# Causal attention: one small reciprocal for four distinct rows of sums, a later Gelu, and the splits of Q and K on GpSimd

### What does this kernel compute?

```python
# x: (1, 2048, 128); 16 heads, Q and K 8 wide per head, V 32 wide per head
def _L1_attn_ref(x, Wk, bk, Wv, bv, Wf, bf):
    Q = _split_heads(x, H)
    K = _split_heads(x @ Wk + bk, H)
    V = _split_heads(x @ Wv + bv, H)
    scores = einsum('bhqd,bhkd->bhqk', Q, K) + causal_mask
    attn = softmax(scores, axis=-1)
    o = einsum('bhqk,bhkd->bhqd', attn, V)
    o = o.transpose(0, 2, 1, 3).reshape(B, S, -1)
    return x + gelu(o, approximate=False) @ Wf + bf

def _L1_ffn_ref(x, w1, b1, w2, b2):
    return relu(x @ w1 + b1) @ w2 + b2

x = x + 0.5 * fp4_ffn(layernorm(x))
x = x + linear_attention_block(layernorm(x))
x = x + 0.5 * fp4_ffn(layernorm(x))
x = x + 0.5 * _L1_ffn_ref(layernorm(x))
x = x + _L1_attn_ref(layernorm(x))        # the stage of this change
x = x + 0.5 * _L1_ffn_ref(layernorm(x))
```

### What does the change do?

Three things are changed. For every group but the last, four transfers gather the four distinct rows of sums (512 values each) into a tile of 128 partitions x 16 values; one VectorE reciprocal inverts it; one transfer stores it to DRAM, and four spread it back over the 32 partitions of each head. The multiplication on GpSimd is placed four cells behind the end of its group, where it was two. The Gelu of chunks 0 to 2 is placed seven cells behind the end of its chunk, where it was three, Wf one cell after that, and the last feed-forward layer from cell 12 on, where it was 9. The split of Q and K is issued by GpSimd in place of VectorE, in four operations instead of five. The last group keeps its old way.

```diff
@@ -73,7 +73,8 @@
 EARLY_PACE = 1.1
 MAX_LEAD = 4
 
-RELU_START, RELU_TILE = 9, 4
+NORM_AT, GELU_AT = 4, 7
+RELU_START, RELU_TILE = 12, 4
 KEYS_START = {2: 9, 3: 32}
 KEYS_MARGIN = 6
 IN_SETS = ("scores", "max", "turn_max", "e_turn", "e_k", "e_v", "wf", "d_turn", "d_hidden", "d_out")
@@ -262,6 +263,7 @@
         pr = ce([RING, GP, 2, CH])
         GT = [ce([GPC, CH]), ce([GPC, CH])]
         DN = [ce([CH]), ce([CH])]
+        DG = [ce([GH * CH // P]), ce([GH * CH // P])]
         qkf = [ce([2, P]), ce([2, P])]
         qkr = [ce([2, P]), ce([2, P])]
         parts = ce([3, 2, CH], BF16)
@@ -414,14 +419,19 @@
             for g in range(MGROUPS):
                 c, end = g // GPC, GROUP_U[g + 1]
                 last = c + 1 == CHUNKS
-                for j in range(TPC):
-                    put(end + 1 + j // 2, "invert", g, j)
-                put(end + 2, "norm", g)
+                if g + 1 < MGROUPS:
+                    put(end + 2, "invert", g)
+                    put(end + 2, "store_inverse", g)
+                    put(end + 3, "spread_inverse", g)
+                    put(end + NORM_AT, "norm", g)
+                else:
+                    for j in range(TPC):
+                        put(end + 1 + j // 2, "invert_last", g, j)
                 if g % GPC == GPC - 1:
-                    put(end + 3, "gelu", c)
+                    put(end + (3 if last else GELU_AT), "gelu", c)
                     for j in range(TPC):
                         t = TPC * c + j
-                        put(end + 4 + (0 if last else j), "wf", t)
+                        put(end + (4 if last else GELU_AT + 1 + j), "wf", t)
                         first = end + (5 if last else RELU_START + RELU_TILE * j)
                         for k, name in enumerate(("f_stats", "d_norm", "d_turn", "d_hidden", "d_out", "d_add")):
                             put(first + k, name, 2 * TILES + t)
@@ -600,13 +610,37 @@
                     sp.dma_start(QS[c % 2][r:r + 2, hp, :], mp[2 * h:2 * h + 2, g % 2, :]
                                  ).then_inc(s_mq[g % 2], 16)
 
+            def gather_sums(g):
+
+                if g + 1 < MGROUPS:
+                    sp.wait_ge(s_dt, g + 1)
+                    w = GH * CH // P
+                    for h in range(GH):
+                        sp.dma_start(DG[g % 2][VD * h:VD * h + VD, :],
+                                     DN[g % 2][VD * h:VD * h + 1, :].rearrange("o (p n) -> o p n", n=w)
+                                     ).then_inc(s_dg[g % 2], 16)
+
+            def store_inverse(g):
+
+                sp.wait_ge(s_rd, g + 1)
+                sp.dma_start(scd[g % 2].rearrange("h (p n) -> (h p) n", n=GH * CH // P), DG[g % 2]
+                             ).then_inc(s_ds, 16)
+
+            def spread_inverse(g):
+
+                sp.wait_ge(s_ds, 16 * (g + 1))
+                for h in range(GH):
+                    sp.dma_start(DN[g % 2][VD * h:VD * h + VD, :], scd[g % 2, h, :].partition_broadcast(VD)
+                                 ).then_inc(s_dnb[g % 2], 16)
+
             def store(n):
                 m, t = n - TILES, tile(n)
                 if m >= TILES:
                     sp.wait_ge(s_xf, m + 1)
                     sp.dma_start(out[0, P * t:P * t + P, :], X[:, t, :]).then_inc(s_out, 16)
 
-            follow(store_parts=store_parts, load_queries=load_queries, turn_max=load_maxima, d_add=store)
+            follow(store_parts=store_parts, load_queries=load_queries, turn_max=load_maxima, d_add=store,
+                   take_d=gather_sums, store_inverse=store_inverse, spread_inverse=spread_inverse)
             sp.wait_ge(s_out, 16 * TILES)
 
         @block.gpsimd
@@ -701,14 +735,27 @@
                 pool.wait_ge(s_xe, t + 1)
                 v.tensor_tensor(X[:, t, :], X[:, t, :], xe[:, t % 2, :], ALU.add).then_inc(s_xp, 1)
 
+            def split(t):
+
+                s, c, j = t % 2, t // TPC, t % TPC
+                a = slice(P * j, P * j + P)
+                pool.wait_ge(s_xeT, t + 1)
+                pool.wait_ge(s_kpc, t + 1)
+                if j == 0 and c:
+                    pool.wait_ge(s_ptd, 48 * c)
+                me.wait(me.did(v.tensor_copy(parts[:, 0, :, a], qkf[s])))
+                me.wait(me.did(v.tensor_tensor(qkr[s], qkf[s], parts[:, 0, :, a], ALU.subtract)))
+                me.wait(me.did(v.tensor_copy(parts[:, 1, :, a], qkr[s])))
+                v.tensor_tensor(parts[:, 2, :, a], qkr[s], parts[:, 1, :, a], ALU.subtract).then_inc(s_pt, 1)
+
             def norm(g):
                 if g + 1 < MGROUPS:
                     o = GT[g // GPC % 2][:, g % GPC, :]
                     pool.wait_ge(s_ot, g + 1)
-                    pool.wait_ge(s_rd, TPC * (g + 1))
+                    pool.wait_ge(s_dnb[g % 2], 16 * GH * (g // 2 + 1))
                     v.tensor_tensor(o, o, DN[g % 2], ALU.mult).then_inc(s_on, 1)
 
-            follow(norm=norm, set_keys=set_keys, tables=tables, x_stats=x_stats, quotients=quotients,
+            follow(norm=norm, split=split, set_keys=set_keys, tables=tables, x_stats=x_stats, quotients=quotients,
                    add_stats_n=lambda t: rstd(1, t + 1, t), g=sum_k,
                    out_add=out_add, out_norm=out_norm, y_add=y_add, y_norm=y_norm,
                    add_stats_d=lambda n: rstd(4, n - TILES + 1, tile(n)), e_stats=lambda t: rstd(5, t + 1, t),
@@ -1174,24 +1221,6 @@
                     dve.wait_ge(s_xp, t - 1)
                 normed(5, t + 1, t, xe[:, t % 2, :], X[:, t, :]).then_inc(s_xe, 1)
 
-            def split(t):
-
-                s, c, j = t % 2, t // TPC, t % TPC
-                a = slice(P * j, P * j + P)
-                dve.wait_ge(s_xeT, t + 1)
-                dve.wait_ge(s_kpc, t + 1)
-                if j == 0 and c:
-                    dve.wait_ge(s_ptd, 48 * c)
-                k = me.did(v.tensor_copy(parts[:, 0, :, a], qkf[s]))
-                me.wait(k)
-                k = me.did(v.tensor_tensor(qkr[s], qkf[s], parts[:, 0, :, a], ALU.subtract))
-                me.wait(k)
-                k = me.did(v.tensor_copy(parts[:, 1, :, a], qkr[s]))
-                me.wait(k)
-                k = me.did(v.tensor_tensor(qkr[s], qkr[s], parts[:, 1, :, a], ALU.subtract))
-                me.wait(k)
-                v.tensor_copy(parts[:, 2, :, a], qkr[s]).then_inc(s_pt, 1)
-
 
             mx_n = [0]
 
@@ -1214,16 +1243,18 @@
                 me.wait(k)
                 v.tensor_tensor(MXS[:, :, :, 1], MXS[:, :, :, 0], MXH, ALU.subtract).then_inc(s_mxn, 1)
 
-            def invert(g, j):
+            def invert(g):
+                dve.wait_ge(s_dg[g % 2], 16 * GH * (g // 2 + 1))
+                v.reciprocal(DG[g % 2], DG[g % 2]).then_inc(s_rd, 1)
+
+            def invert_last(g, j):
                 q = slice(P * j, P * j + P)
                 r = DN[g % 2][:, q]
+                o = GT[g // GPC % 2][:, g % GPC, q]
                 dve.wait_ge(s_dt, g + 1)
-                v.reciprocal(r, r).then_inc(s_rd, 1)
-                if g + 1 == MGROUPS:
-                    o = GT[g // GPC % 2][:, g % GPC, q]
-                    dve.wait_ge(s_ot, g + 1)
-                    dve.wait_ge(s_rd, TPC * g + j + 1)
-                    v.tensor_tensor(o, o, r, ALU.mult).then_inc(s_onl, 1)
+                dve.wait_ge(s_ot, g + 1)
+                me.wait(me.did(v.reciprocal(r, r)))
+                v.tensor_tensor(o, o, r, ALU.mult).then_inc(s_onl, 1)
 
             def add_wf(n):
                 dve.wait_ge(s_wf, n + 1)
```

More of the change, by code:

```diff
@@ L273, in build @@
         scb = nc.dram_tensor("scr_bias", [BIAS_END // P, 3, P], BF16).ap()
+        scd = nc.dram_tensor("scr_sums", [2, GH, CH], F32).ap()
         scr = nc.dram_tensor("scr_parts", [3, 2, P, S], BF16).ap()
@@ L315, in build @@
                                                sem("last_o_normed"), sem("o_gelu"))
+        s_dg, s_ds = [sem("dn_gathered_0"), sem("dn_gathered_1")], sem("dn_inverse_stored")
+        s_dnb = [sem("dn_inverse_spread_0"), sem("dn_inverse_spread_1")]
         s_wf, s_xg = sem("wf"), sem("x_after_causal")
@@ L468, in build @@
         PLAN += causal()
-        for kind in sorted({x[0] for x in PLAN} - {"quotients", "max", "invert"}):
+        for kind in sorted({x[0] for x in PLAN} - {"quotients", "max", "invert_last"}):
             counts = [x[1] for x in PLAN if x[0] == kind and len(x) == 2]
@@ L1237, in _ @@
                    add_stats_d=add_stats_d, f_stats=f_stats, d_norm=d_norm, d_add=d_add, e_stats=e_stats,
-                   e_norm=e_norm, split=split, max=take_max, row_max=row_max,
-                   invert=invert, wf=add_wf)
+                   e_norm=e_norm, max=take_max, row_max=row_max,
+                   invert=invert, invert_last=invert_last, wf=add_wf)
         @block.tensor
```

### Where does the old version spend its time?

How to read it: one execution, slowest core, us unless ns; L and a number is a source line. 1 busy time by engine, 2 the same in 40 slices (tenths; PEclk the granted TensorE clock), 3 DMA queues, 4 the chain that set the end, 5 groups by cost and what they waited for, 6 DMA issues and landing times.

```text
span 1146.1 us, 19853 instructions
## 1 busy us (share of the span) xinstructions
PE 951.0 (83%) x7323; PEld 466.8 (41%) x7341; DVE 794.9 (69%) x1797; ACT 507.5 (44%) x868; POOL 258.1 (23%) x356
## 2 busy tenths in 40 slices
PE   2688878788999776578878889799998989999986
PEld 1444434466777664353323333233322223332225
DVE  7899952557888779637957687667689857778202
ACT  1122322243444323225455444556565656566762
POOL 2567752024555554000200000100000000000000
PEclk9998989999999978759779998899999999999998
DMA  6100000000000001510000500000120000000000
GB/s 191 39 1 1 0 1 1 1 1 1 1 1 1 1 1 43 96 29 2 1 2 2 88 4 4 1 1 6 46 45 1 1 1 4 6 4 1 2 1 10
DMA packets 21998, 18.49 MB, mean 16 GB/s; under 512 B 2720, under 2 KB 21008, under 8 KB 21904
## 3 DMA queue, kind: packets, MB, share of 16 engines
q1 hardware_dynamic: 20992, 16.68, 6.6%
q10 hardware_dynamic: 912, 0.54, 0.2%
HBM read 12.87 MB, written 4.21 MB: 15 GB/s over the span
## 4 chain that ended last, share of the span: by engine, by line
PE 48%; DVE 32%; issue 7%; POOL 6%; ACT 4%; DMA 2%; SPq 1%; ACTq 0%; POOLq 0%; DVEq 0%
DVE arena L1201 9%; PE psum L1602 8%; PE psum L1587 8%; PE psum L1564 5%; PE psum L1529 4%; DVE arena L1221 3%; PE psum L1476 3%; PE psum L1487 2%; PE psum L1445 2%; PE psum L1404 2%; POOL rs L619 2%; ACT arena L866 1%; DVE arena L1051 1%; PE psum L1616 1%; DVE st L975 1%
## 5 line engine op out<-in xcount | busy, mean ns | idle before, releaser
L1201 DVE TENSOR_REDUCE arena<-psum 128x2 f32<-128x1024 f32 (+2 forms) x320 | 333.6, 1056 | 131.1 <-PE psum L1529 70.5
L866 ACT ACTIVATE arena<-psum 128x1024 f32<-128x1024 f32 (+3 forms) x320 | 286.4, 897 | 195.0 <-PE psum L1564 112.2
L1529 PE MATMUL psum<-arena 48*128 48x512 bf16 (+3 forms) x640 | 118.0, 367 | 58.8 <-DVE arena L1201 25.3
L619 POOL TENSOR_TENSOR rs<-ve,mhalf 128x1 f32<-128x1 f32 x128 | 71.1, 560 | 396.4 <-DVE ve L981 396.0
L1587 PE MATMUL psum<-arena 128*32 128x512 f32 (+3 forms) x1280 | 155.9, 560 | 1.3 <-ACT arena L866 1.3
L1602 PE MATMUL psum<-arena,ones 128*32 128x512 f32 (+3 forms) x1280 | 154.9, 557 | 0.0
L1564 PE MATMUL psum<-arena 50*128 50x512 bf16 (+3 forms) x640 | 118.1, 365 | 10.2 <-DVE arena L1201 7.7
L1564 PEld LDWEIGHTS psum<-arena 50*128 50x128 bf16 x640 | 31.5, 93 | 203.6 <-issue 132.3
L1221 DVE RECIPROCAL arena<-arena 128x128 f32<-128x128 f32 x64 | 58.3, 930 | 47.6 <-ACT arena L887 47.6
L709 POOL TENSOR_TENSOR arena<-arena 128x512 f32<-128x512 f32 x15 | 19.0, 1267 | 300.1 <-DVE arena L1221 300.1
L1529 PEld LDWEIGHTS psum<-arena 48*128 48x128 bf16 x640 | 36.5, 95 | 76.1 <-DVE arena L1201 35.0
(11 more groups left out here) (187 smaller groups left out, 1590.7 us busy)
## 6 DMA issues: line engine op xcount, KB each, us to landing
arena<-scr_parts SPq DMA_DIRECT2D x96, 64.0 KB
scr_parts<-arena SPq DMA_DIRECT2D x12, 256.0 KB, 2.6
X<-in_L_attn_src_dram SPq DMA_DIRECT2D x4, 256.0 KB, 4.8
arena<-arena SPq DMA_DIRECT2D x64, 2.0 KB
out_dram<-X SPq DMA_DIRECT2D x16, 64.0 KB, 1.6
arena<-in_c_zsel_dram SPq DMA_DIRECT2D x1, 512.0 KB, 3.7
arena<-in_L_attn_Wk_dram SPq DMA_DIRECT2D x1, 512.0 KB, 4.6
arena<-in_L_attn_Wq_dram SPq DMA_DIRECT2D x1, 512.0 KB, 6.0
```

What stands on the lines that cost most here:

```text
L619: v.tensor_tensor(rs[:, u, t:t + 1], ve[:, u, t:t + 1], mhalf[:, :], ALU.pow).then_inc(s_rstd[u], 1)
L866: v.activation(pr[:, u % RING, pp, :, 0:CH - off], both(("scores", n))[0][:, :, off:CH], ACT.Exp).then_inc(s_p, 1)
L1201: v.tensor_reduce(MXP[:, j, 2 * pp:2 * pp + 2, m], both(("max", g, pp, j, m))[0][:, :, 0:hi - lo], AX_X, ALU.max).then_inc(s_mxd, 1)
L1529: last = mm(o[:, par, 0:w], QS[c % 2][r, hp, P * j:P * j + P], KK[r, hp, lo:hi], start=True, stop=(m < c), skip_group_check=True)
```

### How fast was the old version?

| | |
|---|---|
| median of 3 runs | 1145.31 us (1141.33 to 1146.14) |
| profiled execution, its own time | 1147.92 us |
| its span in the trace | 1146.1 us |
| busy over the span | TensorE 951.0 us (83%), VectorE 794.9 us (69%), ScalarE 507.5 us (44%), GpSimd 258.1 us (23%) |
| busy in 560 to 1100 us (nine stretches of 60 us summed) | TensorE 484.5 us, VectorE 370.4 us of 540 us |
| granted clock of TensorE | 0.76 to 0.97 in the stretches from 500 to 740 us, 0.97 to 1.00 from 740 to 1100 us |
| first and last reciprocal of the sums | start at 528.6 and 1119.1 us |
| DMA engines' share in 500 to 1100 us | 0.00 to 0.04, but 0.26 and 0.20 in the stretches from 620 and 800 us, where the parts of Q and K are stored and loaded |
| longest piece of a transfer on the chain in the causal stage | 8.18 us, from 642.20 us, a transfer within the arena |

### What was expected?

The prediction took TensorE to set the time in the causal stage, so mostly its idle time could be won. It summed 15 + 9 - 3 = 21 us off 1145.3 us to about 1124 us, range 1108 to 1140 us.

### Faster or slower?

New time over old: 0.972, so faster.

The changed kernel takes 1113.82 us (median of 4 runs, 1106.79 to 1115.28), against 1145.3 us before: 31.5 us less, a ratio of 0.972 with a 95% interval of 0.967 to 0.977.

A forecast was written before the change was run, and what follows sets the result against it.

The forecast's parts named there:

- TensorE's idle time in the causal stage is what can be won: Causal stage, 560 to 1100 us: TensorE busy 484.5 of 540 us, so the gain is mostly its idle time there.
- I put the gain at 15 us: Causal stage: taking 60 of 64 reciprocals (about 56 us) and eight splits (about 14 us) from VectorE gains 15 us.
- The prediction counted eight of them: VectorE's splits of Q and K: eight splits of five operations leave it, about 14 us.
- the cost that it feared from them ahead of the first scores: Ahead of the first scores: slower splits on GpSimd, counted with the small transfers in a 3 us cost.
- I put the gain at 9 us: Ends of three chunks: the later Gelu has its input ready, so ScalarE waits only for its own work; gain 9 us.
- The wait at a chunk end was predicted: Chunk end: multiplication 1.27, Gelu 1.65 and table load 1.28 us chained ahead of the next exponentials, about 5 us.
- the Gelu and its table loads stay: Chunk ends: the later place does not remove the Gelu (1.65 us) or its table loads (1.28 us).
- I put 3 us there: Cost of nine small transfers per group on one queue, waited for in order, and slower GpSimd splits: 3 us.
- The four cells: The norm (multiplication) has four cells, which should cover the small transfers and their waits.
- the way to the other side: Queue waits delay maxima loads, or VectorE stalls for its gather, 2 to 3 us in 15 groups: about 1160 us; slower, 0.08.
- The other half of that case: Loads of the maxima for the scores share the transfers' queue; added waits delay them 2 to 3 us per group.
- The 8.18 us that one such load took before: One load of maxima in the kernel before already took 8.18 us on the chain, cited for the slower case.

### Why was the prediction right in its time and wrong in its sum?

**The main cause.** Seven cells between the end of a chunk and its Gelu, instead of three, are what made the gain possible; the largest item that they let through is VectorE's relief. ScalarE works in the order of the list; with the Gelu at three cells it waited for inversion and multiplication of the last group, the exponentials waited behind it, and TensorE behind those, for 6.42, 6.42 and 4.49 us at the three chunk ends. Moved alone, the Gelu took the kernel from 1144.3 to 1132.9 us. With the Gelu (and what follows it) put back in the changed kernel and the small reciprocal and the splits on GpSimd kept it took 1140.0 us, a ratio of 0.998 to the kernel before, and the three waits were 7.96, 9.96 and 8.26 us. With all three parts it took 1113.8 us and they were 3.70, 3.97 and 3.97 us. The relief of VectorE is the second cause and counted in full only beside the first: in the changed kernel, old reciprocals cost 13.3 us (1127.1 us) and splits on VectorE 10.7 us (1124.5 us). By what ended TensorE's waits, 16.5 of the 20.8 us that went were waits for VectorE. The two counts do not contradict each other: with the Gelu back, TensorE's waits for VectorE still fell by 10.9 us against the kernel before, and those at the chunk ends rose by 8.9 us.

**That TensorE's idle time in the causal stage is what can be won: right, and not all.** Its listed waits between first and last scores fell from 61.1 to 40.3 us. Another 9.8 us came from its busy time, for the same matmuls, at a mean granted clock of 0.97 instead of 0.95. The prediction had no term for that; the 0.95 and 0.97 differ only in the stage's first 200 us, where it rose from 0.88 to 0.95.

**"I put the gain at 15 us" for reciprocals and splits taken from VectorE: the wrong step was to let it stand by itself.** TensorE's waits for VectorE did fall, from 31.8 to 15.3 us. But the small reciprocal put alone on the kernel before gave 1143.0 us, ratio 0.9999, since its transfers lengthened the way to the Gelu: TensorE's waits at the chunk ends were 9.59, 9.76 and 8.59 us. Beside the later Gelu the same part gave 7 to 8 us (1132.9 to 1124.5 us), and beside Gelu and splits 13.3 us. The splits alone gave 7.6 us, though GpSimd needs 2.13 us for each. The prediction counted eight of them, those of its window from 480 us; all sixteen move, eight of them ahead of that. Of the cost that it feared from them ahead of the first scores nothing is seen.

**"I put the gain at 9 us" for the later Gelu: right in mechanism, close when alone (11.4 us, of which the three chunk-end waits are 6.7 us), far too small beside the small reciprocal (26.1 us).** The wait at a chunk end was predicted from the kernel before, where the chain from multiplication to exponentials took about 5 us. The change itself puts three transfers in a row ahead of the multiplication, so the Gelu's old place would have cost more in the new kernel than in the old one. That the Gelu and its table loads stay was right: they take 4.78 us, and TensorE still waits about 4 us at each chunk end.

**"I put 3 us there" for the small transfers: mis-sized, and it measured 11.4 us.** Without them, and with the rest of the change kept, the kernel took 1102.4 us. TensorE's waits for VectorE are 4.6 us fewer without them, those for transfers 4.2 us fewer, its busy time 4.0 us less. The four cells do cover the multiplication, but not what the prediction named as the way to the other side, VectorE standing still for its gather by 2 to 3 us in each of 15 groups: it stood before the small reciprocal for 8.6 us in five groups (and for 15.6 us in a sixth, when it had nothing else to do). One of the five matters most. There a gather stood among the loads of the parts of Q and K and took 7.63 us to land instead of 1.7 us; VectorE stood for 5.09 us and TensorE for 3.60 us, which is most of the 4.6 us. It was the right mechanism, in fewer groups than that case supposed. The other half of that case, loads of the maxima delayed by the new transfers, is not shown: TensorE's 4.2 us of waiting for such a load vanish without the new transfers, but a kernel that has only the splits moved, and none of them, waits 4.4 us. The 8.18 us that one such load took before was of the same kind, with loads of K and Q on either side of it in the queue.

**The sum.** 15 + 9 - 3 = 21 us stood against 31.5 us, inside the range. Singly the three parts (small reciprocal, later Gelu, splits) measured 0, 11.4 and 7.6 us, together 19 us. The remaining 12 us come from their acting together. The pair of Gelu and reciprocal gave 18.7 us, about 7 us over its parts. The two other pairs gave less than their parts: Gelu and splits 16.0 us, reciprocal and splits 3.5 us. So the splits pay in full (10.7 us) only where both others stand. Why they do is not shown; with differences of a few us between medians that each move by several us, these shares are rough, and what part of them is the clock stays open.

### What carries over to other kernels?

When each engine walks one ordered list, price every step by the wait that it puts in front of the next one on its own engine, and do so on the new latencies: a part that shortens the work but lengthens the way (nine transfers for 3.7 us of reciprocals per group) is worth nothing until its reader is moved back as far. Measure such parts in pairs, since alone they mislead: this one measured 0.9999 alone and 13.3 us in place. And look for where small transfers are waited for in order by a busy engine; here that was the gather ahead of a 245 ns reciprocal, and the transfers together cost 11.4 us. Look also for what else stands in their queue at that moment: the one gather that hurt TensorE was issued between 24 loads of 64 KB, and took 7.63 us instead of 1.7 us.

### What did the runs show of the hardware?

TensorE's granted clock stood at one of two levels in these traces, 0.50 or 1.00 of the full clock (1.2 and 2.4 GHz): the first matmuls of a step, a pair of 512 columns, took 0.61 us at the lower and 0.39 us at the higher. It was low behind every wait at a chunk end, in the kernel before and in the changed one. These are 5 us from each, with the clock as the first number after POOL (waits of 6.42, 6.42 and 4.49 us, then of 3.70, 3.97 and 3.97 us):

```profile
591.00:596.00 5.00, 4.37 (x27) 1.25 (x31) 2.03 (x5) 2.36 (x4) 0.00 (x0) 0.50 0.00 0
735.00:740.00 5.00, 4.57 (x22) 0.67 (x22) 2.32 (x2) 2.22 (x3) 0.00 (x0) 0.50 0.00 0
921.00:926.00 5.00, 4.52 (x28) 1.01 (x29) 2.30 (x2) 2.27 (x3) 0.00 (x0) 0.66 0.00 0
```

```profile
592.50:597.50 5.00, 4.58 (x36) 1.93 (x37) 2.13 (x2) 2.50 (x6) 1.23 (x3) 0.50 0.00 0
720.50:725.50 5.00, 4.92 (x33) 1.27 (x34) 3.01 (x5) 1.88 (x3) 0.00 (x0) 0.66 0.00 0
902.00:907.00 5.00, 4.92 (x32) 1.38 (x33) 1.92 (x2) 1.87 (x2) 0.00 (x0) 0.66 0.00 0
```

So a shorter wait did not keep the clock up. The fall can also come a little later than the wait: behind the one that ended at 720.58 us the first pair of matmuls still took 0.39 us, and the pair at 722.49 us 0.61 us. The wait of 3.60 us behind the slow gather has its own: from 803 to 810 us the granted clock was 0.52.

The difference between the two kernels lies elsewhere, in the first 200 us of the stage (before, then after); behind them the clock is 0.98 in both:

```profile
511.40:711.40 200.00, 170.33 (x1737) 66.86 (x1740) 145.47 (x217) 99.27 (x150) 16.85 (x20) 0.88 0.08 15
```

```profile
507.20:707.20 200.00, 179.42 (x1945) 71.04 (x1944) 136.22 (x202) 112.06 (x166) 29.09 (x41) 0.95 0.12 26
```

In the kernel before the clock was 0.51 from 549 to 559 us and 0.53 from 685 to 696 us, at no end of a chunk. Ahead of the first TensorE had been busy for 6.42 of 10 us, with VectorE busy for 9.86 of them; ahead of the second for 8.50 of 10 us. The changed kernel had 1.00 from 543 to 563 us and from 675 to 705 us. That fewer waits for VectorE kept the clock up there fits these rows, but no run here takes the one without the other.
